# Ten softmax normalisations moved from GpSimd, between row scatters, to ScalarE, as eight scaled copies each

**Profiler page.** The page is one execution under the profiler, slowest core; times in us unless marked ns, Lnnn a source line. Parts: engine busy times, 40 slices in busy tenths (PEclk is TensorE's granted clock), DMA queues, the critical chain, the costliest instruction groups (busy, mean ns, idle before and its releaser), DMA issues.

```text
span 829.7 us, 17903 instructions
## 1 busy us (share of the span) xinstructions
PE 723.2 (87%) x5420; PEld 614.9 (74%) x5420; DVE 530.7 (64%) x1744; ACT 417.2 (50%) x1251; POOL 655.3 (79%) x903
## 2 busy tenths in 40 slices
PE   5979999989898989889989999999499889859875
PEld 4868888878787878766648889998388778738754
DVE  1765566878778686865541566664288777757662
ACT  1367566655565555535322677665376554626410
POOL 1254435798989898998888888888888888888883
PEclk9999999999998999989989999999699999988998
DMA  9900001332222222426468566665699998879644
GB/s 301 331 3 2 2 1 50 104 130 84 83 77 77 83 77 89 165 89 235 147 228 264 163 207 191 183 201 173 215 288 329 310 295 276 273 244 306 212 156 133
DMA packets 77662, 140.53 MB, mean 169 GB/s; under 512 B 13686, under 2 KB 60033, under 8 KB 77056
## 3 DMA queue, kind: packets, MB, share of 16 engines
q1 hardware_dynamic: 50896, 63.26, 25.3%
q0 software_dynamic: 19968, 52.34, 17.2%
q10 hardware_dynamic: 6704, 23.80, 9.2%
HBM read 73.80 MB, written 69.73 MB: 173 GB/s over the span
## 4 chain that ended last, share of the span: by engine, by line
POOL 47%; PE 22%; DVE 10%; issue 9%; DVEq 5%; DMA 3%; ACT 2%; ACTq 0%; POOLq 0%; SPq 0%
POOL token_parts L452 24%; POOL bias_o L423 13%; POOL routed_rows L429 10%; PE ps L1179 4%; PE ps L1168 4%; PE ps L1070 3%; PE ps L1155 2%; PE ps L1120 2%; PE ps L1091 2%; PE ps L1082 1%; DVEq L743 1%; DVE nmax L719 1%; DVEq L734 1%; DMA mid<-in_ctx_t 1%; ACT att L508 1%
## 5 line engine op out<-in xcount | busy, mean ns | idle before, releaser
L423 POOL MEMSET bias_o<- 128x320 bf16 x416 | 164.3, 395 | 0.1
L429 POOL DMA_INDIRECT routed_rows<-x_n,slots x120 | 125.0, 1042 | 25.1 <-issue 19.7
L1382 PE MATMUL ps<-big,att 128*128 x448 | 121.5, 395 | 18.5 <-DVE att L994 17.5
L1367 PEld LDWEIGHTS ps<-att 128*128 128x128 f32 x832 | 111.7, 196 | 33.8 <-ACT att L592 23.9
L1367 PE MATMUL ps<-att 128*128 128x128 f32 x832 | 113.0, 280 | 22.4 <-ACT att L605 22.4
L452 POOL DMA_INDIRECT token_parts<-hid,place x112 | 112.8, 1007 | 18.5 <-issue 18.2
L592 ACT ACTIVATE att<-ps 128x512 f32<-128x512 f32 x104 | 62.1, 597 | 87.1 <-PE ps L1355 54.0
L1382 PEld LDWEIGHTS ps<-big,att 128*128 128x128 f32 x448 | 78.2, 195 | 30.9 <-issue 24.1
L605 ACT ACTIVATE att<-big 128x256 f32 x224 | 80.4, 411 | 1.4 <-issue 1.0
L508 ACT ACTIVATE att<-ps,nmax 128x154 f32<-128x154 f32 x176 | 65.8, 405 | 28.7 <-DVE nmax L719 28.7
L518 ACT ACTIVATE att<-ps 128x512 f32<-128x512 f32 (+1 forms) x96 | 48.1, 552 | 49.6 <-PE ps L1155 49.4
(11 more groups left out here) (243 smaller groups left out, 1495.8 us busy)
## 6 DMA issues: line engine op xcount, KB each, us to landing
mid<-routed_rows SPq DMA_DIRECT2D x224, 138.0 KB
big<-token_parts ACTq DMA_DIRECT2D x19, 768.0 KB, 6.8
x_n<-token_parts ACTq DMA_DIRECT2D x9, 768.0 KB
routed_rows<-pad_row SPq DMA_DIRECT2D x1, 4416.0 KB
routed_rows<-pad_row SPq DMA_DIRECT2D x32, 138.0 KB
big<-in_x SPq DMA_DIRECT2D x4, 1024.0 KB, 15.6
big<-in_w_moe SPq DMA_DIRECT2D x2, 2048.0 KB, 9.3
big<-in_w_moe SPq DMA_DIRECT2D x1, 4096.0 KB, 14.2
```

The source lines that it names most:

```text
L423: nc.gpsimd.memset(bias_o[:].bitcast(BF16)[:, 0:PAUSE], 0.0).then_inc(s_pause, 1)
L429: nc.gpsimd.indirect_dma_start(rows, bass.IndirectOffsetOnAxis(ap=slots[:, t, k:k + 1], axis=0), normed(t), None).then_inc(s_sca[t // TB % ...
L1367: ins = M(ps[:, 2 + p % 2, j * P:(j + 1) * P], w_up[p % 2][:, j, c * P:(c + 1) * P], xt(p)[:, j * 256 + c * P:j * 256 + (c + 1) * P], star ...
L1382: ins = M(ps[:, 6 + p % 2, j * D:(j + 1) * D], h_t[:, p % 2, j * P:(j + 1) * P], w_exp[:, bass.ds(e, 1), 256:512].rearrange("p a n -> p (a ...
```

**Timings so far.**

| | us |
|---|---|
| median of 3 runs | 833.47 (832.5 to 833.61) |
| profiled execution | 831.86 |
| its span in the trace | 829.7 |
| POOL busy | 655.3 (79%) |
| PE busy | 723.2 (87%) |
| DVE busy | 530.7 (64%) |
| ACT busy | 417.2 (50%) |

**Reference program.**

```
x = x + tanh(g_xattn) * attention(layernorm(x), ctx, mask)   # 8 heads of 64, softmax over 154
h = layernorm(x)
scores = sigmoid(h @ gate.T); 4 of 8 groups, then 6 of 32 experts per token (on scores + bias)
w = 2.5 * scores[chosen] / sum
moe = sum over the 6 experts of  w * (relu(h @ up_e.T)**2 @ down_e.T)
x = x + tanh(g_ffn) * (moe + relu(h @ sup.T)**2 @ sdown.T)
```

**Patch.**

`ACT_NORM` holds the tiles from 12 on with T % 4 of 0 or 1: 12, 13, 16, 17, 20, 21, 24, 25, 28, 29. POOL normalises only tiles below 10. ScalarE normalises a tile of `ACT_NORM` in the slot after its exponentials, behind `save_q`, with eight activations of 128x154 in place, each a copy with a per-partition scale. PE waits on a semaphore of its own for these tiles. Line numbers behind the first added line move by one to twelve.

```
+ACT_NORM = tuple(t for t in range(10, NT) if t % 4 in (0, 1))
...
+        s_pna = sem("prob_ready_by_act")
...
-                if T not in DVE_NORM:
+                if T < 10:
                     normalise(T)
...
+            def normalise(T):
+                act.wait_ge(s_rs, T + 1)
+                for h in range(NH):
+                    p1 = prob[T % 3][:, h * JP:h * JP + J]
+                    ins = A.activation(p1, p1, ACT.Copy, scale=rsum[:, T % 2, h:h + 1])
+                ins.then_inc(s_pna, 1)
...
                 if T + 1 < NT:
                     save_q(T + 1)
+                if T - 1 in ACT_NORM:
+                    normalise(T - 1)
                 if T % 4 == 3 and T >= 7:
                     logits_exp((T - 7) // 4)
...
             def probs_t(T, g):
                 if g == 0:
-                    early = len([t for t in DVE_NORM if t <= T])
                     if T in DVE_NORM:
-                        pe.wait_ge(s_pnv, early)
+                        pe.wait_ge(s_pnv, DVE_NORM.index(T) + 1)
+                    elif T in ACT_NORM:
+                        pe.wait_ge(s_pna, ACT_NORM.index(T) + 1)
                     else:
-                        pe.wait_ge(s_pn, T + 1 - early)
+                        pe.wait_ge(s_pn, T + 1)
```

**Estimate beforehand.** POOL's row scatters and the first expert output, within 1.1 us, set the expert scatters' start at 468.08. 23.0 - 1.5 - 1.6 - 0.6 + 1.1 = 20.4 us off 833.47 gives 813.1; 8-in-10 range 808.5 to 823.5.

**After the run.** Run time went down by 2.6%.

The changed kernel takes 810.85 us (median of 4 runs, 809.34 to 811.66) where the kernel before, run beside it, takes 832.99 (831.2 to 833.61): a ratio of 0.9736, with a 95% interval of 0.9713 to 0.9758. That is 22.1 us less. The forecast was 20.4 less, 813.1. A second comparison on another chip gave 812.2 (809.85 to 812.42, 5 runs) and a ratio of 0.9728 [0.9703, 0.9754].

The account below looks back on a forecast made before the run.

Parts of the forecast that it names:

- The start of the experts waits for two things: Expert scatters, beginning at 468.08, need POOL through with 192 row scatters and the first expert output, finished at 466.98.
- the slack ahead of the first expert scatter: Between first expert output (466.98) and first expert scatter (468.08): 1.1 us, counted as gained besides.
- The ceiling of 23.0: Attention stage, slots 14, 18, 22, 26, 30 as short as slot 10: 23.0 us, 11.8 of it the port block.
- the five stretches: Attention stage from slots 14, 18, 22, 26 and 30, expected to shorten by 3.80, 4.07, 4.76, 4.76 and 5.60 us.
- The two deductions for scatters: Scatters still slowing DVE: 1.5 us between L744 and L769, and 1.6 us on `norm_in`, over five slots.
- slot 10's length: Attention stage without the hold, scatters or low clock: 10.92 us between `norm_in` starts; 8.78 for the stretch compared with slot 30.
- the 5.0 at the upper bound: `norm_in` meeting a whole 1.0 us scatter in each of five slots: 5.0 us lost at most.
- The 0.6 set aside for ScalarE: Added copies delaying PE: cost 0, at the high end 0.3 us in each of five slots; 0.6 deducted in all.
- the room of 3.1 us: ScalarE in slot 17: eight copies could take 3.1 us before PE loses time; slot 18 has PE's idle besides.
- the clock stays low: Rival: PE still idles in five slots and its matmuls stay slow; only 10.7 us gained, 822.8 us, chance 0.17.
- the second normalisation of a pair: POOL's normalisation beside `norm_in` (L744 in slot 30) holds DVE ahead of `norm_out`: 11.8 us in five slots.
- POOL's margin: Before the experts: POOL through with row scatters at 442.3, first output at 444.0, so POOL off the path by 1 or 2 us.

Follow-up runs that it names:

- doubled copies: The changed kernel with a drain and eight unscaled copies added behind the eight scaled ones of each of the ten tiles: 817.08 us, ratio 0.9805.

**Why the prediction was right.**

**The start of the experts waits for two things.** Right, and the step that mattered most. The first output moved by 20.14 us and the slack ahead of the first expert scatter by 0.82 more (1.10 to 0.28), which is the 20.96 of the first scatter (1.0 of it already there in slot 10, so by these traces the change moved it by 20.0). Each of the kernels in which POOL was not freed as far (one normalisation of a pair taken away or moved, or the clock alone) fell short, since POOL came to the experts 4.3 to 5.8 us after the output.

**The ceiling of 23.0.** It was nearly reached: 21.4 in the five stretches, against 23.0 - 1.5 - 1.6 = 19.9 predicted. The two deductions for scatters were together twice what was lost, 1.6 us and not 3.1. The stretches show where: slot 14 stayed 0.64 us and slot 30 0.44 above slot 10's length, the others 0.14 to 0.27. From L755 to L780 slot 18 takes 211.73 - 208.80 = 2.93, halfway between 3.28 and 2.68 as assumed; but `norm_in` lost at most 0.22 us to one (0.60 against 0.38), not 1.6 in all and far from the 5.0 at the upper bound. POOL was idle at the end of the stretch, as said: it waits for the new rows in each of the five blocks, from 2.02 us down to 1.52. But the stretch from slot 31 to the first output, which the prediction had unchanged, took 2.1 longer (110.74 for 108.68), 1.35 of it a low clock in slot 33. From slot 10 to the first output 19.15 us were gained, where the prediction's terms give 23.0 - 1.5 - 1.6 - 0.6 = 19.3. That these agree so closely is in part luck: the terms were too low by 2.1, and something it did not foresee took 2.1 back.

**The added copies.** 0.33 us each, as chosen between 0.27 and 0.42, and they end where PE does not yet wait. The 0.6 set aside for ScalarE was 0. The doubled copies confirm the room of 3.1 us: 2.6 + 1.9 = 4.5 us of copies gave a wait of 1.40.

**The clock.** The five spells of low clock are gone, so the rival "the clock stays low" (822.8) did not come. The reason given was too simple. The prediction took 2.27 us of idle time as one after which the clock stays up and 3.13 as one after which it falls, and put 0.9 safely below. The runs have it low after 1.10, 1.16, 1.40 and 1.43, and high after 2.15, 2.24 and 2.60. In the changed kernel itself it fell in slot 33, after 2.28 where 2.27 had left it up, and cost 3.32 - 1.97 = 1.35 us; in the second run of the same kernel the same place took 1.97. The idle time ahead of `norm_out`'s transposes became 0.34 to 0.84 and not 0.9, and after these the clock was up each time, in both runs. Nothing here shows that it would be after any time as short.

**What holds DVE.** The place was right, the cause only half. The prediction had the second normalisation of a pair at fault, as though it were fixed there. Removing the first alone, or moving the second and removing nothing, freed DVE in two blocks as well. What was removed is a tie to GpSimd's pace, 42.7 to 44.4 us a block where the rest need 39.5. That also explains why both normalisations had to go: 37.9 us of scatters alone fit under 39.5 with 1.6 to spare, which is the 1.5 to 2.0 that POOL now waits, and one normalisation more, 2.25, does not. The prediction's own sum did not depend on it, as it took both away.

**POOL's margin.** The prediction had POOL through 1 to 2 us before the first output. It is done at 440.52 + 0.97 + 0.4 = 441.9, near the 442.3 forecast, but 5 us before the output, which came at 446.84 and not 444.0. Both of the prediction's dates were those of the ceiling, 1.7 us apart. From the row that lets block 5's scatters begin (330.56, predicted 329.9) the output took 116.3 us and not the 114.1 of the prediction's dates, 1.35 of that by the low clock in slot 33, and the 72 scatters took 111.3 and not 112.4. These two make the other 3.3.

**What is left over.** The span fell by 21.6. From the first expert scatter, 20.96 earlier, to the last 2.0 us more were gained, and behind the last 1.4 given back. The prediction had both stages unchanged. I have no cause for either. The second run of the changed kernel took 349.1 us from the first expert scatter to the last where the first took 345.6, and the kernels with other edits 346.8 to 350.2, so the 2.0 are no sure effect of the change.

**Still open.** What brings the clock down. The idle time just ahead alone does not tell, and nothing here varied what PE did further back.

**What to carry to other kernels.**

When two engines share a port, add up over a whole block what the one off the path has to do (here GpSimd) and set it against what the others need: if it is the longer, the hold will show on whatever instruction stands there, and moving work about only postpones it. Before taking work off a path, list everything that its end waits for together and how far each is behind the last; here that decides between 4, 15, 22 and 29 us. A delay ahead of TensorE can cost more than its length where the clock falls in it, and a few dummy matmuls in the idle time, no longer than it, won some 3.6 of 12.4 us back here, by medians whose intervals overlap.

**What the runs showed of the hardware.**

- A copy on ScalarE from SBUF to SBUF, 128x154 in fp32, in a row of eight: 0.33 us with a scale from a pointer, 0.235 without (the kernel with doubled copies).
- GpSimd's tensor_tensor held other instructions of DVE too, not only `norm_in`: a tensor_tensor of 128x128 with both inputs in SBUF took 2.12 us for 0.29, and a copy of 128x24 2.49 for 0.28. In these traces DVE waits for what is left of the other's instruction: 1.53 us when it began 0.89 us behind, 2.58 when it began at nearly the same time. The Trainium skill ("SBUF — State Buffer", Who interferes with whom) says that a VectorE instruction in a two-port mode contends with GpSimd, and one with two SBUF inputs with a GpSimd instruction that reads SBUF; the tensor_tensor's row agrees with the second, and the copy's and the tensor_scalars' rows are in line with the first, though no row shows an instruction's mode. It also says that whoever issues first has the ports and the other is held. The row at 249.67 begins 0.48 us before POOL's at 250.15 and still ends 0.16 after it, so by that rule the order of start that the profile gives would not be the order at the port; nothing here shows the order at the port itself.
- TensorE's granted clock over the matmuls that followed was 0.50, 0.57 and 0.53 of full, nearly all at the lower level of 1.2 GHz, after idle times of 1.10, 1.16 and 1.40 us, and 1.00 after 2.15, 2.27 and 2.60.
- A matmul of 128x128 in fp32 shows as two records, 0.23 us together in a row of twenty (4.63 us).
